# A gated cross-attention block on eight cores: normalisations moved to GpSimd, one more probability group in 16-bit parts, and new orders on four engines

### What is the reference?

```python
def _layernorm(x, eps=1e-05):
    return (x - mean(x)) / sqrt(var(x) + eps)

def _ternary(w):
    scale = max(mean(|w|), 1e-08)
    return clip(round(w / scale), -1, 1)

# x (4, 1024, 256), ctx (4, 77, 256), 16 heads of 16 channels, FF = 1024, float32
q, k, v = layernorm(x) @ Wq, ctx @ Wk, ctx @ Wv
x = x + tanh(g_xattn) * (softmax(q k^T over 77 keys) v) @ Wo
h = gelu(layernorm(x) @ ternary(W1)^T + b1)
x = x + tanh(g_ffn) * (h @ ternary(W2)^T + b2)
```

### What does the change do?

- Group 3 of the probabilities is cut into float16 parts too: one more p_hi on ScalarE, one more p_lo on VectorE, for each half.
- The normalisation (x - mean) * rstd goes from VectorE to GpSimd for half 1 of the first layernorm and for both halves of the second: six instructions of 128x256.
- The Wo product is written into the banks of the attention output, so its waits for exponentials go.
- |W| is summed in 2 pieces of 128x1024 instead of 4 of 128x512.
- The last maxima product of half 1 uses banks 6 and 7 and waits for a maximum instead of an exponential.
- The Gelu table is asked for after the sums of |W2|, instead of at the very end.
- TensorE runs ten float32 dummies instead of nine at the start, then the keys, then the first transposes, then two float16 dummies.
- The lists of all four engines have new orders.

```diff
-    W_PARTS = 4
+    W_PARTS = 2
-    SPLIT = ((0, 1, 2), (0, 1, 2))
-    HI_ACT = ((0, 1, 2), (0, 1, 2))
+    SPLIT = ((0, 1, 2, 3), (0, 1, 2, 3))
+    HI_ACT = ((0, 1, 2, 3), (0, 1, 2, 3))
-        mx_first = [[0, 2], [6, 0]]
+        mx_first = [[0, 2], [6, 6]]
-        wo_bank = [[bank[2], bank[3]], [bank[7], bank[5]]]
+        wo_bank = o_bank
...
+            def normalize(w, c, j, src, dst):
+
+                pool.wait_ge(rstd_set[w][c], j + 1)
+                nc.gpsimd.tensor_scalar(dst[:, j, :], src[:, j, :], mean_var[w][c][:, j, 0:1],
+                                        rstd[w][c][:, j:j + 1], ALU.subtract, ALU.mult).then_inc(xn_set[w][c], 1)
...
             inverse_deviation(1, 0, 0)
+            normalize(1, 0, 0, x2[0], x2n[0])
             inverse_deviation(1, 0, 1)
+            normalize(1, 0, 1, x2[0], x2n[0])
             inverse_deviation(1, 1, 0)
+            normalize(1, 1, 0, x2[1], x2n[1])
             inverse_deviation(1, 1, 1)
+            normalize(1, 1, 1, x2[1], x2n[1])
...
             maxima_T(0)
-            weight_size(0, W1_s, in_w1, 2)
+            weight_size(0, W1_s, in_w1, 1)
             exponentials(0, 0)
             exponentials(0, 1)
-            probs_high(0, 0)
-            probs_high(0, 1)
             exponentials(0, 2)
             exponentials(0, 3)
+            probs_high(0, 0)
+            exponentials(0, LEFT)
+            probs_high(0, 1)
+            maxima_T(1)
             probs_high(0, 2)
-            exponentials(0, LEFT)
-            maxima_T(1)
-            weight_size(0, W1_s, in_w1, 3)
+            probs_high(0, 3)
...
             gate_tanh()
             weight_size(1, W2_s, in_w2, 0)
+            exponentials(1, LEFT)
             weight_size(1, W2_s, in_w2, 1)
-            weight_size(1, W2_s, in_w2, 2)
-            weight_size(1, W2_s, in_w2, 3)
+            gelu_table()
             output_T(1, 0)
             x2_T(0)
...
             maxima(1, 0)
-            second_queries_low()
+            leftover_maxima(1)
             maxima(1, 1)
-            leftover_maxima(1)
...
-            normalize(1, 0, 0, x2[0], x2n[0])
             head_outputs(1, 0)
-            normalize(1, 0, 1, x2[0], x2n[0])
             head_outputs(1, 1)
-            weight_scale(1)
+            nearest(0, W1_s, 1)
             ternary(0, W1_t, 1)
...
-                    pe.wait_ge(*exp_ready(0, 1))
+                    pe.wait_ge(mx_red[1], 1)
...
-                if c == 0:
-                    pe.wait_ge(*exp_ready(1, 2 + j))
-                elif j:
-                    pe.wait_ge(*exp_ready(1, LEFT))
-                else:
-                    pe.wait_ge(wsum_set[1], 1)
-                    pe.wait_ge(*exp_ready(1, 1))
...
-            keep_busy(9)
+            keep_busy(10)
+            keys()
             token_transposes(0, 0)
-            keys()
+            fill(2, 3, (ones_set, 2))
             token_transposes(0, 1)
...
+            output_transposes(0, 0)
+            attend(1, 0)
+            output_transposes(0, 1)
             left_scores_shift(1, 0)
+            project(0, 0)
             left_scores_shift(1, 1)
-            output_transposes(0, 0)
-            output_transposes(0, 1)
-            attend(1, 0)
+            project(0, 1)
             attend(1, 1)
-            project(0, 0)
-            project(0, 1)
             attend(1, 2)
             attend(1, 3)
             attend(1, LEFT)
```

More of the change, by code:

```diff
@@ L323, in _ @@
             chain(nc.gpsimd.memset(KL_hi[:, :, LH:], 0.0))
-            inverse_deviation(0, 0, 0)
             chain(nc.gpsimd.memset(KL_lo[:, :, LH:], 0.0))
@@ L328, in _ @@
             band(lmask[:, :].rearrange("p (s a) -> p s a", s=2), [[-P // 2, 2], [-NL, HQ]], [[P // 2, 2], [NL, HQ]], NL)
+            inverse_deviation(0, 0, 0)
             inverse_deviation(0, 0, 1)
+            left_keys_for_maxima()
             band(pmask[:, :], [[-KP, 2]], [[KP, 2]], KP)
             assert done[0] == N_CONST["masks"], done
+            left_keys(KL_hi, kT_hi, kT_hi_set, kl_hi_set)
             inverse_deviation(0, 1, 0)
             inverse_deviation(0, 1, 1)
-            left_keys(KL_hi, kT_hi, kT_hi_set, kl_hi_set)
-            left_keys_for_maxima()
-            left_keys(KL_lo, kT_lo, kT_lo_set, kl_lo_set)
+            normalize(0, 1, 0, x_s[1], xn[1])
             pool.wait_ge(pool_chain, done[0])
+            normalize(0, 1, 1, x_s[1], xn[1])
             for V, mask, r, b in v_kinds:
@@ L341, in _ @@
             assert done[0] == N_CONST["V"], done
+            values(0)
+            left_keys(KL_lo, kT_lo, kT_lo_set, kl_lo_set)
             pair_keys_low()
-            values(0)
             values(1)
@@ L348, in _ @@
             inverse_deviation(1, 0, 0)
+            normalize(1, 0, 0, x2[0], x2n[0])
             inverse_deviation(1, 0, 1)
+            normalize(1, 0, 1, x2[0], x2n[0])
             inverse_deviation(1, 1, 0)
+            normalize(1, 1, 0, x2[1], x2n[1])
             inverse_deviation(1, 1, 1)
+            normalize(1, 1, 1, x2[1], x2n[1])
+            output_base(1)
             output_base(0)
-            output_base(1)
         @block.scalar
@@ L460, in _ @@
             selectors_copy()
+            keys_T()
             first_tokens_T(0)
-            keys_T()
             first_tokens_T(1)
@@ L465, in _ @@
             first_queries_high(1)
+            values_copy(0)
             second_tokens_T()
-            values_copy(0)
             weight_size(0, W1_s, in_w1, 0)
-            weight_size(0, W1_s, in_w1, 1)
             values_copy(1)
@@ L488, in _ @@
             probs_high(1, 1)
+            exponentials(1, 3)
             probs_high(1, 2)
-            exponentials(1, 3)
             output_T(0, 0)
-            exponentials(1, LEFT)
+            probs_high(1, 3)
             output_T(0, 1)
@@ L505, in _ @@
             gelu(0, 3)
+            gelu(0, 4)
             hidden_high(0, 0)
-            gelu(0, 4)
+            gelu(0, 5)
             hidden_high(0, 1)
-            gelu(0, 5)
             x2_T(1)
@@ L514, in _ @@
             hidden_high(0, 3)
-            gated_bias()
             gelu(1, 0)
@@ L519, in _ @@
             gelu(1, 2)
+            gated_bias()
             gelu(1, 3)
             gelu(1, 4)
+            hidden_high(1, 1)
             gelu(1, 5)
-            hidden_high(1, 1)
-            hidden_high(1, 2)
             gelu(1, 6)
             gelu(1, 7)
+            hidden_high(1, 2)
             hidden_high(1, 3)
-            gelu_table()
         @block.vector
@@ L657, in _ @@
             statistics(0, 0, 0, x_s[0], in_x[0], 16)
-            variance(0, 0, 0)
-            statistics(0, 0, 1, x_s[0], in_x[0], 16)
             for c in range(HALVES):
                 nc.vector.memset(nm[c][:, :, :, :], 0.0).then_inc(nm_zero, 1)
+            nc.vector.memset(ones_h[:, :], 1.0).then_inc(ones_set, 1)
+            statistics(0, 0, 1, x_s[0], in_x[0], 16)
+            variance(0, 0, 0)
             variance(0, 0, 1)
@@ L664, in _ @@
             normalize(0, 0, 1, x_s[0], xn[0])
[L665 to L668, removed]
             keys_low()
@@ L671, in _ @@
             pair_keys_high(1)
+            statistics(0, 1, 0, x_s[1], in_x[1], 16)
             pair_keys_high(2)
-            normalize(0, 1, 0, x_s[1], xn[1])
+            variance(0, 1, 0)
+            statistics(0, 1, 1, x_s[1], in_x[1], 16)
             pair_keys_high(3)
             nc.vector.memset(warm[:, :], 0.0).then_inc(warm_set, 1)
+            variance(0, 1, 1)
             first_queries_low(0)
-            normalize(0, 1, 1, x_s[1], xn[1])
+            maxima(0, 0)
             first_queries_low(1)
-            maxima(0, 0)
-            nc.vector.memset(ones_h[:, :], 1.0).then_inc(ones_set, 1)
             leftover_maxima(0)
@@ L684, in _ @@
             all_maxima(0, 1)
+            second_queries_low()
             maxima(1, 0)
-            second_queries_low()
+            leftover_maxima(1)
             maxima(1, 1)
-            leftover_maxima(1)
             all_maxima(1, 0)
@@ L692, in _ @@
             probs_low(0, 2)
+            probs_low(0, 3)
             weight_scale(0)
@@ L697, in _ @@
             probs_low(1, 1)
-            nearest(0, W1_s, 1)
-            ternary(0, W1_t, 0)
             probs_low(1, 2)
+            probs_low(1, 3)
             residual(0, 0)
@@ L704, in _ @@
             residual(0, 1)
+            ternary(0, W1_t, 0)
             statistics(1, 0, 1, x2[0], x2_set[0], 2)
             variance(1, 0, 1)
-            normalize(1, 0, 0, x2[0], x2n[0])
             head_outputs(1, 0)
-            normalize(1, 0, 1, x2[0], x2n[0])
             head_outputs(1, 1)
-            weight_scale(1)
+            nearest(0, W1_s, 1)
             ternary(0, W1_t, 1)
@@ L717, in _ @@
             residual(1, 1)
+            weight_scale(1)
             statistics(1, 1, 1, x2[1], x2_set[1], 2)
             variance(1, 1, 1)
-            normalize(1, 1, 0, x2[1], x2n[1])
             nearest(1, W2_s, 0)
```

(73 more changed lines are left out.)

### What does the profiler show before the change?

How to read it: one execution, slowest core, us unless ns; L and a number is a source line. 1 busy time by engine, 2 the same in 40 slices (tenths; PEclk the granted TensorE clock), 3 DMA queues, 4 the chain that set the end, 5 groups by cost and what they waited for, 6 DMA issues and landing times.

```text
span 54.3 us, 1320 instructions; the slowest of 8 cores (52.9 to 54.3 us)
## 1 busy us (share of the span) xinstructions
PE 47.1 (87%) x454; PEld 40.0 (74%) x454; DVE 37.1 (68%) x91; ACT 35.9 (66%) x85; POOL 20.9 (38%) x59
## 2 busy tenths in 40 slices
PE   1999079999999939999999998899999999999900
PEld 1997089987887406989789897689857989879700
DVE  1003919868990489954999999989799957187730
ACT  0802480433894799877999981987999998893000
POOL 3752784997229208000430074005800199600000
PEclk9999999999999999999999999999999999999999
DMA  0389999979950000000000000000000000000252
GB/s 0 75 238 241 267 336 258 308 183 424 320 211 6 12 0 0 0 6 12 0 0 6 0 0 0 0 0 0 12 0 0 0 0 0 0 0 12 89 201 97
DMA packets 2023, 4.50 MB, mean 83 GB/s; under 512 B 224, under 2 KB 992, under 8 KB 1760
## 3 DMA queue, kind: packets, MB, share of 16 engines
q1 hardware_dynamic: 1872, 4.33, 26.4%
q10 hardware_dynamic: 144, 0.08, 0.7%
HBM read 3.89 MB, written 0.52 MB: 81 GB/s over the span
## 4 chain that ended last, share of the span: by engine, by line
PE 55%; DVE 23%; DMA 8%; POOL 4%; issue 3%; ACT 2%; DVEq 0%; POOLq 0%
PE psum L1011 13%; DMA x_s<-x 8%; PE psum L992 7%; PE psum L786 4%; DVE stats L534 4%; DVE x L611 4%; PE psum L807 3%; PE psum L793 3%; DVE o_s L604 3%; PE psum L940 3%; PE psum L769 3%; PE psum L777 3%; PE psum L868 3%; POOL rstd L260 3%; DVE w_int L636 3%
## 5 line engine op out<-in xcount | busy, mean ns | idle before, releaser
L451 ACT ACTIVATE h_f<-psum,small_s 128x256 f32<-128x256 f32 x16 | 7.0, 473 | 1.0 <-PE psum L992 0.9
L646 DVE TENSOR_TENSOR h_lo<-h_f,h_hi 128x512 f16<-128x512 f32 x8 | 5.5, 723 | 2.8 <-ACT h_hi L358 2.8
L1011 PE MATMUL psum<-W_t,h_hi 128*128 128x256 f16 x32 | 7.3, 273 | 0.1
L1011 PE MATMUL psum<-W_t,h_lo 128*128 128x256 f16 x32 | 7.3, 272 | 0.0
L571 DVE TENSOR_REDUCE nm_pair<-psum 128x16 f32<-128x1024 f32 x4 | 4.9, 1219 | 2.2 <-PE psum L823 2.2
L420 ACT ACTIVATE probs<-psum 128x512 f32<-128x512 f32 x10 | 5.7, 604 | 0.7 <-PE psum L879 0.7
L992 PE MATMUL psum<-x2T_lo,W_t 128*128 128x256 f16 x32 | 6.1, 273 | 0.0
L992 PE MATMUL psum<-x2T_hi,W_t 128*128 128x256 f16 x32 | 6.1, 273 | 0.0
L257 POOL TENSOR_TENSOR var_eps<-mean_var,eps 128x1 f32<-128x1 f32 x8 | 1.7, 208 | 9.7 <-DVE mean_var L538 9.7
L744 PE MATMUL psum<-ones 128*128 128x128 f32 x18 | 4.2, 430 | 1.1 <-DVE ones L656 1.1
L309 POOL TENSOR_TENSOR y<-x,b_g 128x512 f32<-128x512 f32 x2 | 3.7, 1862 | 3.9 <-ACT b_g L441 3.9
(11 more groups left out here) (131 smaller groups left out, 123.3 us busy)
## 6 DMA issues: line engine op xcount, KB each, us to landing
W_s<-W SPq DMA_DIRECT2D x2, 1024.0 KB, 10.7
x_s<-x SPq DMA_DIRECT2D x2, 256.0 KB, 5.1
out<-y SPq DMA_DIRECT2D x4, 128.0 KB, 1.7
Wk_s<-Wk SPq DMA_DIRECT2D x1, 256.0 KB, 5.1
Wq_s<-Wq SPq DMA_DIRECT2D x1, 256.0 KB, 5.6
Wv_s<-Wv SPq DMA_DIRECT2D x1, 256.0 KB, 6.1
Wo_s<-Wo SPq DMA_DIRECT2D x1, 256.0 KB, 10.2
small_s<-small SPq DMA_DIRECT2D x1, 133.0 KB, 9.7
```

Of the source, the lines that this page charges most:

```text
L451: nc.scalar.activation(h_f[c][:, f, :], f_bank[n % 3][:, 0:TOK], ACT.Gelu, bias=b1[:, f:f + 1]).then_inc(gelu_done, 1)
L646: nc.vector.tensor_tensor(h_lo[c][:, 2 * i:2 * i + 2, :], h_f[c][:, 2 * i:2 * i + 2, :], h_hi[c][:, 2 * i:2 * i + 2, :], ALU.subtract).the ...
L1011: ins = nc.tensor.matmul(y_bank[c][j][:, 0:D], part[c][:, f, cols], W2_t[:, f, :], start=(f == 0 and part is h_hi), stop=(f == FT - 1 and ...
```

### How fast was the old version?

| what | value |
|---|---|
| median of 2 runs | 56.2 us (55.95 to 56.44) |
| the profiled execution's own time | 56.11 us |
| its span on the slowest core | 54.3 us |
| spans of the 8 cores | 52.9 to 54.3 us |
| busy: TensorE (PE) / VectorE (DVE) / ScalarE (ACT) / GpSimd (POOL) | 47.1 / 37.1 / 35.9 / 20.9 us |
| share of PE, DVE, POOL in the chain that ended last | 55% / 23% / 4% |

### Faster or slower?

The edit cost 6.6% of the run time.

| | before | changed kernel |
|---|---|---|
| median | 56.19 us (55.82 to 56.96, 10 runs) | 60.78 us (59.76 to 61.28, 11 runs) |
| ratio to the kernel before | | 1.066, 95% interval 1.058 to 1.074 |
| span of the profiled execution | 54.3 us | 58.0 us (its own time 59.76 us) |
| busy PE / DVE / ACT / POOL | 47.1 / 37.1 / 35.9 / 20.9 us | 46.9 / 36.3 / 35.2 / 28.6 us |

The change made the kernel 6.6% slower, with slightly less work on three engines and 7.7 us more on GpSimd. So the loss is 4.6 us between the medians and some 3.7 us by the ratio. The page of the changed kernel shows where: the utilisation in 40 slices of 1.45 us, and the chain that ended last.

The account below looks back on a forecast made before the run. TensorE was taken to bound the kernel from about 22 us, handing over to VectorE between 25 and 34 us. Savings on both, less ScalarE's and GpSimd's added costs, left 0.4 to 0.6 us gained: 55.7 us, range 54.5 to 56.9.

Parts of the forecast that it names:

- The price of the moved instruction: One normalisation on GpSimd was estimated at 0.6 us from that engine's other 128x256 operations.
- each hand-off: GpSimd's normalisation, taken at 0.6 us, was to add 0.2 us each time its values are handed over.
- a sum of 0.4 to 0.6 us gained: Whole kernel: savings less what gives them back, 0.4 to 0.6 us less time.
- The strongest way to the other side: Half 1's outputs wait for ScalarE by a further 1.5 us, kernel 57.5 us; slower by over 2% had chance 0.16.
- exponentials ahead of the high parts: ScalarE: four exponentials run ahead of the first high part, part of the way to 57.5 us.
- the table load ahead of the output copies: ScalarE loads the Gelu table, 1.28 us, before half 1's transposed outputs, where it had idled 1.35 us.
- The front counted as zero: Kernel's start: keys go first, but the first normalisation comes about as much later, counted as 0.
- The MLP as unchanged: Behind the MLP's first product, about 15 us of almost gapless products were taken as unchanged.
- TensorE's saving: Group 3's products in f16: some 0.7 us less TensorE work per half, 1.4 in all, against two 0.1 us dummies.
- VectorE's relief: VectorE loses six normalisations of 0.40 us and gains two low parts of 0.68: 1.0 us less.

### Why was the prediction wrong?

The main cause: each of the second layernorm's four normalisations takes 1.23 to 1.49 us on GpSimd, against 0.40 on VectorE, and they lie on the only path to the MLP. Put back alone on VectorE, they bring the changed kernel from 60.78 to 56.45 us, 4.3 of the 4.6 us lost between the medians, and its ratio to the kernel before from 1.066 to 1.006: nine tenths of the loss either way.

**The price of the moved instruction.** This is the step that failed: the prediction took 0.6 us for a normalisation on GpSimd, estimated from its other 128x256 operations, and so 0.2 us more for each hand-off, in a sum of 0.4 to 0.6 us gained. Those others multiply two tensors (0.61 us); the moved one subtracts and multiplies by per-partition values and took 1.23 us with VectorE idle. Beside VectorE it was worse: 1.38 and 1.49 us with the rounding of W2 and the low parts of the MLP, 2.28 us in a test beside those low parts, and the inverse deviation took 0.98 instead of 0.56 us beside the rounding of W1. The Trainium skill, "SBUF — State Buffer", section "Who interferes with whom", says that GpSimd's one read port is the second of VectorE's, and that a VectorE instruction with two SBUF inputs, or in a mode with two ports, contends with it; these rows agree, and so does the first of the four, which took 1.23 us beside VectorE's head outputs, whose large input is in PSUM. The Trainium skill, "GPSIMD Engine Reference", section 3, gives GpSimd about twice VectorE's time for an addition of two tensors; for the moved instruction, which is another one, the ratio here is 1.23 to 0.40, or 3.1, and the measurement decides.

**How often it is paid.** The prediction priced a hand-off by itself and not its place in GpSimd's list. GpSimd runs its list in order, so the second subtile's inverse deviation waits for the first subtile's normalisation. From mean and variance to normalised values the second subtile took 3.76 us, and 1.45 with VectorE normalising. Of these 2.3 us some 1.1 are the wait behind the first normalisation, 0.4 the slower inverse deviation and 0.8 the slower normalisation. From the first residual to the first MLP product a full-clock core of the changed kernel took 8.62 us, and 6.57 with VectorE normalising: 2.05 us more. Half 1 then adds 0.6 us before the first output product of the MLP, and 1.45 where it is the only half on GpSimd. A list with both inverse deviations ahead of both normalisations was not tried.

**The clock.** The prediction left it out. During the 2.05 us wait TensorE was nearly idle, and behind it four of eight cores were granted 1.2 instead of 2.4 GHz, so that the Wo product of half 1 took 3.1 us instead of 2.0 on the slowest. With 18 dummy products in the wait, the clock stayed full on all eight cores, and from half 0's first transpose of normalised values to its first MLP product every core took 4.82 us instead of up to 6.30; the kernel took 59.09 us, though its interval overlaps that of the changed kernel. On a full-clock core the changed kernel is behind the one with the four normalisations on VectorE by 2.05 us at the first MLP product, 0.56 more at the first output product of the MLP and 0.19 more at the end, 2.8 in all. The 1.2 to 1.5 us of the clock bring it to 4.0 to 4.3. The medians differ by 4.3 us and the two ratios by some 3.4, so this sum holds within about 1 us.

**The strongest way to the other side.** The prediction named ScalarE: exponentials ahead of the high parts, and the table load ahead of the output copies, at 57.5 us. That did not happen. The copy came 3.6 us after the first residual, as against 3.8 us before, and ScalarE then idled 2.98 us. GpSimd was named in the same text and priced at 0.2 us, so the rival was sought on the wrong engine.

**The front counted as zero.** The prediction put nothing on the front. Half 1's first normalisations on GpSimd delay the first exponential by 1.0 us (10.1 us or more after the first query product, 9.2 with them on VectorE). That this did not show in the start times of the changed kernel's slowest core is luck of the comparison: its first query product came 1.3 us earlier than on the slowest core of the kernel before, within the spread of the eight cores of either kernel. With these two on VectorE as well the kernel took 57.1 us, not faster: in its profile two of eight cores fell to the lower clock in the front and lost 0.9 and 1.6 us there. Whether the new order of keys and dummies brings that on was not separated.

**The MLP as unchanged.** The prediction took some 15 us of almost gapless products behind the first MLP product as unchanged. On full-clock cores they took 15.74 us before, 16.90 in the changed kernel and still 16.15 with the four normalisations on VectorE, where TensorE stands idle for 0.5 us ahead of the first output product; the cause of that stays open. So even without GpSimd's four the gain of the sum did not come.

**What was right.** The attention got shorter: first exponential to first residual took 10.17 instead of 11.21 us. What TensorE's saving, VectorE's relief and the new orders each gave of this was not separated. On the full-clock cores with all six normalisations on VectorE, the whole from first query product to last y takes 42.1 to 42.2 us; the slowest core of the kernel before took 42.6, and its other full-clock cores 42.2 to 43.6. So without GpSimd's normalisations the change can give some tenths of a microsecond where the clock holds. The order of TensorE's list was not the cause: with half 1's Wo product ahead of the wait the first MLP product came at 36.2 to 36.9 us, and the kernel still took 60.52 us, since the wait of 2.1 us then stood ahead of half 1's MLP.

### What carries over to other kernels?

An instruction moved to another engine must be priced by the same kind of instruction there, with its operands and number of operations, and then placed in that engine's list: what stands behind it there pays for it too. Off the critical engine is not off the critical path, since moving a short link of a serial chain to a slower engine lengthens the chain even if it frees the busy one. A wait of 2 us on TensorE can cost more than its length when long products follow, so look at the granted clock behind each new gap, core by core.

### What did the runs show of the hardware?

- On GpSimd, with 128x256 float32: two operations with per-partition values 1.23 us, two with constants at most 1.07, one with a per-partition value 0.92, two tensors 0.61 to 0.72. I had not expected the one-tensor forms to be the dearer ones.
- The same GpSimd instruction took 1.23 us with VectorE idle, 1.23 beside VectorE instructions whose large input is in PSUM, and up to 2.28 us beside VectorE's subtractions of two tensors in SBUF.
- Behind one and the same TensorE wait of 2.05 us the granted clock fell to half on four of eight cores that run the same program, and stayed full on the other four. With half 0's two normalisations back on VectorE it fell behind a wait of 2.26 us on four of eight, and with half 1's Wo product moved ahead, behind a wait of 2.12 us, on none. So one core, or one trace, does not show what such a gap costs. All 12 recorded executions of the changed kernel have a core whose mean clock is below full; where those stretches lay is known for the profiled one alone.
